# Attention shifts: a transfer into the two slots of Q replaced by ScalarE copies, and the lead of the maxima cut from ten units to eight

**Profiler page.** One profiled execution on the slowest core, in us unless ns is written; L12 is line 12 of the kernel. 1 busy time (PEld: TensorE's weight loads), 2 busy tenths in 40 slices (PEclk: granted clock), 3 DMA queues, 4 the chain that ended last, 5 costly groups with the idle time before them and its releaser, 6 DMA issues.

```text
span 165.6 us, 4461 instructions; the slowest of 8 cores (162.5 to 165.6 us)
## 1 busy us (share of the span) xinstructions
PE 151.0 (91%) x1874; PEld 106.2 (64%) x1874; DVE 119.8 (72%) x215; ACT 95.8 (58%) x142; POOL 24.4 (15%) x36
## 2 busy tenths in 40 slices
PE   0699799999999999999999999999999999979950
PEld 0258455656666566565665666666799999969930
DVE  4130699988899999999999899805069779158753
ACT  3137000588889787788887967999752464222100
POOL 8919600032033000000000000110001100001000
PEclk9999999999999999999999999999999999999998
DMA  4699695233120000000000000000150000710000
GB/s 96 171 284 226 155 192 117 65 96 95 21 79 6 0 6 0 4 0 4 4 0 4 0 4 0 4 6 0 31 229 0 4 2 2 201 52 4 0 32 32
DMA packets 6675, 9.25 MB, mean 56 GB/s; under 512 B 1104, under 2 KB 4016, under 8 KB 6656
## 3 DMA queue, kind: packets, MB, share of 16 engines
q1 hardware_dynamic: 6560, 8.77, 20.1%
q0 software_dynamic: 96, 0.20, 0.5%
HBM read 6.30 MB, written 0.28 MB: 40 GB/s over the span
## 4 chain that ended last, share of the span: by engine, by line
PE 70%; DMA 11%; issue 8%; ACT 5%; DVE 2%; POOL 1%; SPq 1%; POOLq 0%; DVEq 0%
PE psO L477 21%; PE wide L459 14%; PE wide L440 11%; PE psO L413 7%; DMA share_in<-share_scratch 4%; DMA xT_sb<-xT 3%; ACT probs L662 3%; PE wide L575 3%; PE wide L577 2%; PE wide L576 2%; DMA QX<-q_parts 2%; PE wide L609 2%; PE psM L493 2%; PE psM L499 2%; PE wide L400 1%
## 5 line engine op out<-in xcount | busy, mean ns | idle before, releaser
L768 DVE TENSOR_REDUCE maxima<-wide 128x2 f32<-128x1024 f32 x64 | 77.4, 1222 | 11.0 <-PE wide L440 10.2
L662 ACT ACTIVATE probs<-wide 128x1024 f32<-128x1024 f32 x64 | 65.6, 1025 | 17.1 <-PE wide L459 15.8
L477 PE MATMUL psO<-probs,VX 128*32 128x128 f32 x1024 | 41.0, 278 | 0.3
L440 PE MATMUL wide<-KX,QX 32*128 32x512 f32 x128 | 31.4, 486 | 1.5 <-DMA QX<-q_parts 1.1
L477 PEld LDWEIGHTS psO<-probs,VX 128*32 128x32 f32 x1024 | 24.2, 109 | 13.2 <-issue 10.7
L459 PE MATMUL wide<-QX,KX 32*128 32x256 f32 x256 | 32.1, 328 | 0.0
L459 PEld LDWEIGHTS wide<-QX,KX 32*128 32x128 f32 x256 | 18.9, 183 | 11.1 <-issue 9.1
L730 ACT ACTIVATE silu_sb<-wide 128x512 f32<-128x512 f32 x16 | 9.6, 599 | 20.1 <-PE wide L577 16.3
L575 PE MATMUL wide<-x1T_hi,w_hi 128*128 128x256 f32 x64 | 20.3, 317 | 0.0
L577 PE MATMUL wide<-x1T_hi,w_lo 128*128 128x256 f32 x64 | 18.0, 281 | 0.0
L576 PE MATMUL wide<-x1T_lo,w_hi 128*128 128x256 f32 x64 | 18.0, 281 | 0.0
(11 more groups left out here) (92 smaller groups left out, 107.4 us busy)
## 6 DMA issues: line engine op xcount, KB each, us to landing
w_in<-w SPq DMA_DIRECT2D x8, 256.0 KB, 4.0
share_in<-share_scratch SPq DMA_DIRECT2D x2, 768.0 KB, 6.6
w_sb<-w SPq DMA_DIRECT2D x8, 128.0 KB, 4.8
KX<-k_parts SPq DMA_DIRECT2D x6, 128.0 KB, 3.9
KX<-k_parts SPq DMA_DIRECT2D x3, 256.0 KB, 3.8
xT_sb<-xT SPq DMA_DIRECT2D x2, 256.0 KB, 4.1
share_in<-share_scratch SPq DMA_DIRECT2D x2, 256.0 KB, 4.9
QX<-q_parts SPq DMA_DIRECT2D x3, 128.0 KB, 4.0
```

Source lines behind the costliest of these rows:

```text
L440: last = nc.tensor.matmul(target[:, head * BANK:(head + 1) * BANK], QX[rows, at, token:token + P], KX[rows, at, half * BANK:(half + 1) * B ...
L477: last = nc.tensor.matmul(psO[at:at + VCOLS, pg % 2 * P:(pg % 2 + 1) * P], VX[:, j * KT + k, 2 * pair + head, :], probs[:, n % PBUF, head ...
L662: nc.scalar.activation(probs[:, n % PBUF].rearrange("p h t -> p (h t)"), wide[buffer_of("scores", n)][:, :], ACT.Exp, scale=SCALE).then_in ...
L768: nc.vector.tensor_reduce(maxima[:, pg % 2, half, :, tile], wide[buffer_of("maxima", m)][:, :].rearrange("p (h k) -> p h k", h=2), AX_X, A ...
```

**Timings so far.**

- median of 3 runs (lowest to highest): 166.64 us (166.48 to 167.03)
- the profiled execution: time / span of its slowest core: 167.66 us / 165.6 us
- spans of the cores: 162.5 to 165.6 us
- PE, DVE, ACT busy: 151.0, 119.8, 95.8 us
- 60 to 75 us: PE, DVE, ACT busy: 14.93, 14.01, 12.30 of 15 us
- granted TensorE clock, slowest core: 0.996

**Reference program.**

```python
# x (4, 1024, 128), 16 heads of 8 columns, 8 experts of 256, 2 taken per token
qkv = jnp.einsum('bse,ef->bsf', x, w_qkv)
q, k, v = ...                                  # (b, head, s, 8)
scores = jnp.einsum('bhsd,bhtd->bhst', q, k) / sqrt(8)
attn = softmax(scores, axis=-1)
out = jnp.einsum('bhst,bhtd->bhsd', attn, v)
x = layernorm(x + einsum('bse,ef->bsf', out, w_out))
# expert layer: router, softmax, top 2, gate/up/down of each expert, weighted sum
probs = softmax(einsum('bsh,eh->bse', x, router_w))
weights, indices = top_k(probs, 2)
h13 = einsum('bsh,ehi->bsei', x, w13)
gate, up = split(h13, 2)
y = einsum('bsei,eih->bseh', silu(gate) * up, w2)
x = layernorm(x + weighted sum of the two taken y)
```

**Change tried.** Row 3 of a slot held the maxima, and rows 0 to 2 the terms of Q; now row 0 holds them and the terms lie in rows 1 to 3 (the same in K). The joined maxima are written into a wider tile, 33 columns of which are transposed per token tile, so that the maxima of the pair's two heads land on partitions 0 and 32 of PSUM. ScalarE copies each of these rows, 256 columns on one partition, straight into row 0 of its slot of Q; the copy through `shift_sb` and the DMA are gone. GpSimd clears the wider tile once. The maxima run eight units ahead instead of ten, the turn comes one step after the last unit instead of two, and `AT_TURN` is one step later. `AT_X1`, `AT_ROUTE` and `AT_SHARES` follow from `AHEAD` and come two steps later.

```diff
--- before.py
+++ after.py
@@ -57,8 +57,8 @@
 DEPTH = H // SLOTS
 ROW_GROUPS = [(0, 1), (1, 2), (2, 4)]
 
-AHEAD = 10
-TURN_AFTER = 2
+AHEAD = 8
+TURN_AFTER = 1
 IDLE_FIRST, IDLE_STEP, IDLE_MORE = 32, 6, 3
 IDLE_UNTIL = 8
 IDLE_COLS = 256
@@ -176,8 +176,7 @@
         VX = sb("VX", [P, KEY_TILES, H, VCOLS])
         probs = sb("probs", [P, PBUF, QH, G])
         maxima = sb("maxima", [P, 2, 2, 2, GT])
-        row_max = sb("row_max", [P, 2, 2, GT])
-        shift_sb = sb("shift_sb", [2 * GT, P], F32R)
+        row_max = sb("row_max", [P, 2, GT, 2 * SLOT])
         oT_sb = sb("oT_sb", [P, 2, P])
         inv_sum = sb("inv_sum", [P, QH, GT])
         att_sb = sb("att_sb", [P, GROUPS, GT, E])
@@ -238,7 +237,7 @@
 
         keys_scored, max_done, row_max_ready = sem("keys_scored"), sem("max_done"), sem("row_max_ready")
         max_turned = sem("max_turned")
-        shift_copied, shift_in = sem("shift_copied"), sem("shift_in")
+        row_max_cleared, shift_laid = sem("row_max_cleared"), sem("shift_laid")
         scores_ready, exp_done, pv_done = sem("scores_ready"), sem("exp_done"), sem("pv_done")
         out_copied, out_turned, normalized = sem("out_copied"), sem("out_turned"), sem("normalized")
 
@@ -267,7 +266,7 @@
 
             first, last = ROW_GROUPS[i]
             columns, pitch = parts.shape[2], parts.shape[1] * parts.shape[2]
-            rows = tile[t:t + 1, first:first + 1, :].bitcast(F32)
+            rows = tile[t + 1:t + 2, first:first + 1, :].bitcast(F32)
             source = parts[first // 2 * (P // 2) + first % 2:, part, :].bitcast(F32)
             every = 2 // (last - first)
             engine.wait_ge(part_ready[part], splits)
@@ -313,16 +312,6 @@
             sp.dma_start(router_sb[:, :], router_t).then_inc(weights_in, 16)
             sp.dma_start(xres_sb[:, :, :, :], xres.rearrange("p (g t h) -> p g t h", g=GROUPS, t=GT)).then_inc(xres_in, 16)
 
-            def load_shift(pg):
-
-                g, pair = divmod(pg, PAIRS)
-                slot, at = slot_of(pair)
-                sp.wait_ge(shift_copied, pg + 1)
-                row = slot * SLOT + TERMS
-                first = QX[row:row + 1, at:at + 1, g * G:(g + 1) * G].bitcast(F32)
-                sp.dma_start(bass.AP(first.tensor, first.offset, [[SLOT * DEPTH * OWN, 2], [P, GT], [1, P]]),
-                             shift_sb[:, :].bitcast(F32)).then_inc(shift_in, 16)
-
             def spread_shares(g):
 
                 sp.wait_ge(shares_copied, g + 1)
@@ -334,7 +323,6 @@
                                  row.to_broadcast([P, (last - first) * G])).then_inc(shares_in[g], 16)
 
             for pg in range(PGS):
-                load_shift(pg)
                 if pg < NX - WBUF:
                     e = WBUF + pg
 
@@ -353,6 +341,7 @@
 
             nc.gpsimd.memset(KX[:, :, :].rearrange("p a t -> p (a t)").bitcast(F32), -1.0).then_inc(kx_cleared, 1)
             nc.gpsimd.memset(ident[:, :], 0.0).then_inc(ident_step, 1)
+            nc.gpsimd.memset(row_max[:, :, :, :], 0.0).then_inc(row_max_cleared, 1)
             pool.wait_ge(ident_step, 1)
             nc.gpsimd.affine_select(out=ident[:, :], in_=ident[:, :], compare_op=ALU.not_equal, fill=1.0, base=0,
                                     pattern=[[-1, P]], channel_multiplier=1).then_inc(ident_ready, 1)
@@ -448,7 +437,7 @@
                 slot, at = slot_of(pair)
                 if j == 0:
 
-                    pe.wait_ge(shift_in, (pg + 1) * 16)
+                    pe.wait_ge(shift_laid, 2 * (pg + 1))
 
                 buffer_free("scores", n)
                 target = wide[buffer_of("scores", n)]
@@ -488,9 +477,11 @@
                 misc_reader.append((reader, count))
 
             def turn_max(pg):
-                take_misc(shift_copied, pg + 1)
+                take_misc(shift_laid, 2 * (pg + 1))
                 pe.wait_ge(row_max_ready, pg + 1)
-                nc.tensor.transpose(psM[0:2 * GT, 0:P], row_max[:, pg % 2].rearrange("p h t -> p (h t)"), ident[:, :]).then_inc(max_turned, 1)
+                for t in range(GT):
+                    last = nc.tensor.transpose(psM[0:SLOT + 1, t * P:(t + 1) * P], row_max[:, pg % 2, t, 0:SLOT + 1], ident[:, :])
+                last.then_inc(max_turned, 1)
 
             def turn_out(i):
                 take_misc(normalized, i + 1)
@@ -662,10 +653,13 @@
                 nc.scalar.activation(probs[:, n % PBUF].rearrange("p h t -> p (h t)"), wide[buffer_of("scores", n)][:, :], ACT.Exp, scale=SCALE).then_inc(exp_done, 1)
 
             def copy_shift(pg):
+
+                g, pair = divmod(pg, PAIRS)
+                slot, at = slot_of(pair)
                 act.wait_ge(max_turned, pg + 1)
-
-                need(act, shift_in, pg * 16)
-                nc.scalar.copy(shift_sb[:, :], psM[0:2 * GT, 0:P]).then_inc(shift_copied, 1)
+                for head in range(2):
+                    row = (slot + head) * SLOT
+                    nc.scalar.copy(QX[row:row + 1, at, g * G:(g + 1) * G], psM[head * SLOT:head * SLOT + 1, 0:G]).then_inc(shift_laid, 1)
 
             def copy_out(pg):
                 act.wait_ge(pv_done, (pg + 1) * PER_PAIR)
@@ -773,7 +767,10 @@
                 dve.wait_ge(max_done, (pg + 1) * UNITS)
 
                 need(dve, max_turned, pg - 1)
-                nc.vector.tensor_tensor(row_max[:, pg % 2], maxima[:, pg % 2, 0], maxima[:, pg % 2, 1], ALU.max).then_inc(row_max_ready, 1)
+                if pg == 0:
+                    dve.wait_ge(row_max_cleared, 1)
+                heads = row_max[:, pg % 2].rearrange("p t (h r) -> p h t r", r=SLOT)
+                nc.vector.tensor_tensor(heads[:, :, :, 0], maxima[:, pg % 2, 0], maxima[:, pg % 2, 1], ALU.max).then_inc(row_max_ready, 1)
 
 
             made = [0]
@@ -971,7 +968,7 @@
 
 
 WBUF = 4
-AT_TURN = ENTRIES // GROUPS + 13
+AT_TURN = ENTRIES // GROUPS + 14
 AT_PROJECT = AT_TURN + 2
 AT_X1 = ENTRIES - AHEAD + 3
 AT_ROUTE = AT_X1 + 1
```

**Effect.** Run time went up by 5.7%.

The changed kernel took 176.03 us (median of 4 runs, 175.84 to 176.77) against 166.62 us, 1.057 times as long (95% interval 1.053 to 1.061). The forecast was 167.4 us, in a range of 164.8 to 169.8, so the time lies 6.2 us above its upper end. From here on a core's trace is that of its run's slowest core, where no other is named: core 4 after, core 1 before.

What follows compares the result with a forecast made beforehand. It took all three engines as nearly full at 1.36 us a step and the shares' store as setting the end. 166.6 + 0.3 (lead-in -2.4, moved units +2.7) + 0.5 (steps) = 167.4 us, range 164.8 to 169.8.

Steps and rivals of the forecast that it cites:

- No wait for the transfer showed, so removing it frees nothing: Transfer of the shifts in the attention steps: no wait for it shows, so removing it gains nothing by itself.
- The lead-in, -2.4 us: Before the first score: two maxima units fewer, where four take 4.75 us, so 2.4 us saved.
- Two units move into full steps, +2.7 us: Attention up to the shares' store: two maxima units move into steps that also score, 1.36 us each, +2.7 us.
- The store of the shares sets the end: After attention: VectorE waited 4.4 us for the shares' transfer, TensorE 1.1 us behind it; moving the store moves the end.
- A step stays as long as it was, +0.01 us: Attention steps: extra transpose and longer copies nearly cancel against overlapping products; 0.01 us a step over 54 steps, +0.5 us.
- Full engines: Attention steps: all three engines nearly full; eight reductions take 9.8 of 10.9 us, eight exponentials 8.2.
- the overlap of score and maxima products: Attention steps: at distance eight both tiles always lie in different row groups, so products can overlap, nearly cancelling the added work.
- The strongest way out on the other side: Attention steps: overlap leaves VectorE alone binding at about 1.32 us a step, 2 us back, ending near 164.9 us.
- ScalarE's copies delay the exponentials in full, 0.05 us a step: Attention steps, slower case: copies delay the next exponentials in full, 0.05 us a step, ending near 169.6 us.

**Why the prediction was wrong.**

**The main cause.** The attention of this kernel is set by a loop over two steps: exponential, maxima product into the buffer that it frees, V products, score products, the exponential two steps on, 2.62 us a round. Even and odd exponentials have a loop each. TensorE turns the maxima of a pair and its output in between: a turn in an even step lands in the loop of the odd exponentials, one in an odd step in that of the even ones. The change put work into the even loop. Eight steps in the middle of the attention went from 10.90 to 12.20 us. There are 56 steps that score and make maxima, so at this rate 7 x 1.30 = 9.1 us; the stretch from the first score product to the last maxima product grew by 11.0 us, of which 2.8 are two steps more at the old pace and 8.2 the slower pace, since the periods at both ends of the stretch rose by less. That is most of the loss of 9.4 us (166.6 to 176.0). By the runs, the 1.30 us are:

- 0.36 us from the step on which the maxima are turned. With only the step numbers of the change (eight ahead, turn one step after) eight steps took 11.26 us. It isn't the lead: the kernel before with its lead of ten and the turn one step later took 11.28, and the changed kernel with its lead of eight and the turn moved by one step fell from 12.20 to 11.85 and from 176.0 to 174.1 us. Before, the turn of the maxima lay in one loop (10.88 us) and that of the output in the other (10.85); the change put both into the same one.
- 0.28 us from the second transpose of each pair: the difference between the kernel with only the step numbers (11.26) and the changed kernel with its copies cut to 2 columns (11.54). The two differ in the transfer and in the short copies as well, so this share is the sum's reading and not a run of its own.
- 0.66 us from the length of ScalarE's copies. With the copies cut to 2 of their 256 columns and nothing else changed, eight steps took 11.54 us and the kernel 171.7.

**No wait for the transfer showed, so removing it frees nothing.** Right. Transfers of shifts were waited for only in the two kernels that kept them and had the turn a step nearer to its scores: 1.6 us once with the lead of eight, and 0.2 us once with the lead of ten.

**The lead-in, -2.4 us.** Right: first maxima product to first score product fell from 12.0 to 9.7 us.

**Two units move into full steps, +2.7 us.** Right in kind: 56 steps now both score and make maxima, where there were 54. At the new pace two steps are 3.05 us.

**The store of the shares sets the end.** Not borne out. In the changed kernel the store left 1.5 us ahead of the first expert product and not 2.8 as before, yet the rest took 46.3 us and not more than the 47.1 of before. In the runs with that distance between 0.5 and 3.1 us the rest took 45.6 to 47.6 us, in no order. Waits of 4.4 us on VectorE and 1.1 on TensorE in one place were read as a chain to the end, which they weren't shown to be.

**A step stays as long as it was, +0.01 us.** This is the step that failed: the term was +0.16 us a step. The costs had been seen, a second transpose and 0.5 us of ScalarE a pair (0.47 measured: two copies of 362 ns for one of 255), and were taken to nearly cancel against an overlap of products. That they would meet in one chain was not looked for. Two readings led there. Full engines: the reductions are 9.8 of 10.9 us, so VectorE seemed to leave no other limit near; but it stood idle for 0.99 of 15 us, in waits for maxima products that the loop through the three buffers held up. And the overlap of score and maxima products, which was to pay for the copies: the kernel before had it already. At a distance of ten the two tiles lie in different row groups in six steps of eight (in one of them the products start at 75.69 and 75.73 us), and every maxima product starts 0.05 us, in one step of eight 0.14 us, after the exponential that it waits for. So a distance of eight had about 0.1 us in eight steps to give at most. The full costs, by the prediction's own figures, would have been 2 x (0.27 + 0.5) us in eight steps, 0.19 us a step, which gives 177 us over 54 steps. That would have been near the time by luck: what lands in the loop of them is 2 x (0.15 + 0.32), 0.12 us a step and near 173 us, and the rest comes from the step on which the turn falls, which no term of the sum had.

**The strongest way out on the other side.** VectorE alone binding at 1.32 us a step came in no run: the shortest period was that of before, 1.36 us a step.

**ScalarE's copies delay the exponentials in full, 0.05 us a step.** The kind was right, the size not. Two pairs in eight steps at 0.5 us each are 0.125 us a step and not 0.05, which over 54 steps ends near 173.7 us and not 169.6. In the runs the copies' length costs 0.66 us in eight steps, 0.08 a step.

Copies of 2, 128 and 256 columns took ScalarE 149, 255 and 362 ns, 0.84 ns a column and about 147 ns besides, on 1, 4 and 1 partitions; a row of 256 on one partition costs ScalarE as much as the 128-partition copy of 256 columns (0.37 us). The Trainium skill, page "ScalarE: Activation LUTs", section "What ACT_TABLE_LOAD costs", puts an ACTIVATE with immediate scale and bias at 186 ns + 0.833 ns for each column, whatever the function. The trace agrees on the price of a column; the fixed part is 147 ns in these copies, and the exponentials of 1024 columns took 1024 ns where that sum gives 1039.

**A second, smaller cause, in part open.** The granted clock. In the changed kernel TensorE is busy less in the last steps of the attention (core 4: 4.42 and 4.49 of 5 us from 115 to 125 us; the slowest core before: 4.79 to 5.00 from 105 to 120), and some cores are then granted less. Windows of core 4 and of core 0 of the same run (stretch, its length, then busy us of PE, PEld, DVE, ACT and POOL, granted clock, DMA share, GB/s):

```profile
120.00:125.00 5.00, 4.49 (x80) 3.22 (x84) 2.22 (x18) 4.29 (x8) 0.73 (x1) 0.94 0.00 0
125.00:130.00 5.00, 5.00 (x63) 3.91 (x56) 0.43 (x2) 2.94 (x5) 0.00 (x0) 0.72 0.07 13
```

```profile
120.00:125.00 5.00, 4.48 (x85) 3.09 (x83) 2.22 (x18) 4.33 (x8) 0.73 (x1) 1.00 0.01 3
125.00:130.00 5.00, 5.00 (x67) 4.80 (x67) 1.37 (x4) 3.45 (x7) 0.00 (x0) 1.00 0.30 94
```

Core 4 needed 14.7 us from the last maxima product to the first expert product, core 0 13.2; so about 1.5 us of the slowest core's span. The loss does not hang on it: core 0, at the full clock, still took 171.1 us where the slowest core of the kernel before took 165.6. The three cores that kept the full clock there averaged 171.0 us, the other five 173.1. Before, no core fell in that stretch. Why one core falls and another with the same busy time doesn't, no run here tells apart.

**What to carry to other kernels.**

Before adding work to a step, follow the chain of waits through one period and write down the loops that close through shared buffers, each with its sum; two loops of nearly the same length can hide behind engines that all look full. Work that comes once per period belongs into the shorter loop, and moving it by one step is a change of its own that has to be timed alone. Replacing a transfer that nobody waits for by a copy on an engine inside such a loop buys a cost. An engine that shows busy nearly all the time need not be the limit: look at how soon after its releaser each instruction starts.

**What the runs showed of the hardware that I had not expected.**

- Cores of one run part ways on the clock with the same program and the same busy time: 0.72 of full speed on core 4 against 1.00 on core 0 in the same stretch. The levels are 2.4 and 1.2 GHz; in the kernel before with the turn three steps after, core 5 ran at 0.50, 1.2 GHz, from 120 to 125 us, after 4.29 us of TensorE work in the 5 us from 110 on.
- The extra fp32 transpose of 33 columns against the identity shows as 0.27 us long but adds only 0.15 us to the chain (0.35 for two, 0.20 for the one of 4 columns before).
